# Attention hops of a two-layer graph network: step distances, orders and waits of three engines rearranged

**Profiler page.** How to read it: one execution, slowest core, us unless ns; L and a number is a source line. 1 busy time by engine, 2 the same in 40 slices (tenths; PEclk the granted TensorE clock), 3 DMA queues, 4 the chain that set the end, 5 groups by cost and what they waited for, 6 DMA issues and landing times. The chain is left out here.

```text
span 9275.3 us, 246972 instructions
## 1 busy us (share of the span) xinstructions
PE 7186.9 (77%) x47197; PEld 5404.1 (58%) x47197; DVE 6261.3 (68%) x27819; ACT 6207.4 (67%) x15860; POOL 6396.1 (69%) x6756
## 2 busy tenths in 40 slices
PE   3677777776699999999997777777776777777775
PEld 2555555555466666666665555556664655655564
DVE  5788888886666666666666666666665666666666
ACT  0588888887456655565655777777775777777774
POOL 4777777776366666666665777777775777777774
PEclk8677777777799999999998999999998999999998
DMA  3222222223377777777775666666666666666665
GB/s 79 53 54 54 54 54 53 54 54 54 95 204 204 208 201 201 202 207 202 207 195 161 184 184 184 183 184 183 184 184 135 189 185 184 183 185 183 185 183 121
DMA packets 1390850, 1403.18 MB, mean 151 GB/s; under 512 B 239511, under 2 KB 1066680, under 8 KB 1390136
## 3 DMA queue, kind: packets, MB, share of 16 engines
q1 hardware_dynamic: 1173398, 951.42, 33.7%
q0 software_dynamic: 216064, 444.28, 21.7%
q10 hardware_dynamic: 876, 2.56, 0.1%
HBM read 888.87 MB, written 183.76 MB: 116 GB/s over the span
## 5 line engine op out<-in xcount | busy, mean ns | idle before, releaser
L622 POOL DMA_INDIRECT tails<-node_rows,idx x4992 | 4711.7, 944 | 2022.2 <-issue 1538.2
L1778 DVE SCALAR_TENSOR_TENSOR acc<-acc,fade,banks 128x129 f32 x4992 | 1721.1, 345 | 1260.1 <-PE banks L1863 875.7
L1863 PE MATMUL banks<-rt,weight_t 128*128 128x129 f32 x9984 | 1423.4, 285 | 758.8 <-DVE acc L1778 729.1
L622 POOL DMA_INDIRECT l_rows<-in_x_dram,l_idx x1664 | 1592.9, 957 | 531.2 <-issue 471.8
L1863 PEld LDWEIGHTS banks<-rt,weight_t 128*128 128x128 f32 x9984 | 1225.9, 193 | 996.8 <-issue 985.6
L1871 ACT ACTIVATE weight_t<-banks 128x512 f32<-128x512 f32 x1248 | 745.4, 597 | 1509.1 <-PE banks L1850 1381.7
L1891 ACT ACTIVATE weight<-att,low 128x128 f32<-128x128 f32 x4992 | 1590.9, 396 | 17.3 <-DVE low L1814 12.5
L1796 DVE TENSOR_TENSOR rt<-banks,tails 128x512 f32<-128x512 f32 x1248 | 862.2, 691 | 938.5 <-DMA tails<-node_rows,idx 688.7
L1843 PE MATMUL banks<-right,window 128*128 128x128 f32 x9984 | 1403.3, 285 | 0.3 <-DVE tile_low L1784 0.2
L1784 DVE CUSTOM_DVE_ANT_0 att<-banks,mask 128x128 f32<-128x128 f32 x4992 | 1237.5, 285 | 128.7 <-PE banks L1843 124.1
L1854 PE MATMUL banks<-rtt,k_sb 128*128 128x512 f32 x2496 | 1313.3, 609 | 1.4 <-ACT rtt L1878 1.4
(11 more groups left out here) (314 smaller groups left out, 9343.0 us busy)
## 6 DMA issues: line engine op xcount, KB each, us to landing
window<-qt SPq DMA_DIRECT2D x4992, 64.0 KB
rel<-rel_kept SPq DMA_DIRECT2D x832, 256.0 KB
rows_in<-tile_rows SPq DMA_DIRECT2D x416, 256.0 KB
rel_kept<-rel SPq DMA_DIRECT2D x416, 256.0 KB
mask<-mask_kept SPq DMA_DIRECT2D x832, 128.0 KB
tails<-node_rows,idx POOLq DMA_INDIRECT x4992
mask_kept<-mask SPq DMA_DIRECT2D x416, 128.0 KB
l_rows<-in_x_dram,l_idx POOLq DMA_INDIRECT x1664
```

The source lines that it names most:

```text
L622: e.indirect_dma_start(out=rows[:, g, t, :], out_offset=None, in_=of, in_offset=bass.IndirectOffsetOnAxis(ap=idx[:, b, first + t:first + t ...
L1778: e.scalar_tensor_tensor(to, to, fade[:, g2, t:t + 1], bank[b_acc + t // 2][:, t % 2 * WIDE:t % 2 * WIDE + WIDE], ALU.mult, ALU.add).then_ ...
L1863: mm = e.matmul(bank[b_acc + t // 2][:, t % 2 * WIDE:t % 2 * WIDE + WIDE], weight_t[:, s.slot(4, 2), t, :], rt[:, s.slot(4, UNROLL), t, :] ...
```

**Starting point.**

| | us |
|---|---|
| median of 3 runs (lowest, highest) | 9271.26 (9247.32, 9277.55) |
| the profiled execution's own time | 9277.25 |
| its span in the trace | 9275.3 |

**Reference program.**

```python
for _ in range(3):
    h, t = agg[head], agg[tail]
    left = h @ q_w
    right = jnp.tanh(rel * t @ k_w)              # rel = edge_emb[edge_type]
    att = jnp.sum(left * right, axis=1)
    seg_max = jax.ops.segment_max(att, head, num_segments=n)
    e = jnp.exp(att - seg_max[head])
    w = e / jax.ops.segment_sum(e, head, num_segments=n)[head]
    summed = jax.ops.segment_sum(w[:, None] * rel * t, head, num_segments=n)
    agg = summed / jnp.maximum(cnt, 1.0)[:, None]     # cnt: edges of each head
    agg = agg / jnp.maximum(jnp.linalg.norm(agg, axis=1, keepdims=True), 1e-12)
    out = out + agg + entity_emb
x = _layernorm(x + out)
```

**Change tried.** Lags and orders of the operations on TensorE, VectorE and ScalarE are set anew, one set for hop 0 and one for hops 1 and 2. The four accumulator updates of a group stand together, no longer interleaved with the product and the four minima. The products rt, the masks and the running minima get rings of eight (before: four); rt and mask move into the memory of `agg`, which is idle while a hop's groups run. With the longer rings several waits go away. SyncE loads the windows (and masks in hops 1 and 2) two iterations later. GpSimd's own program is not touched.

```diff
-                mask = tensor(ctx, f"mask{hop}", [P, UNROLL, GROUP, P], BF16)
-                rt = tensor(ctx, f"rt{hop}", [P, UNROLL, GROUP, WIDE])
+                spare = agg[:, :, :].rearrange("p t d -> p (t d)")
...
+                rt = spare[:, 0:rt_words].rearrange("p (u t w) -> p u t w", u=RING, t=GROUP)
...
-                    if s.live(5):
-                        q = load_sections(s, mybir.EngineType.DVE, at_wide, (z.sections - 1) * WIDE, 5)
-                        s.wait_ge((s_acc, done(5)), (s_fade, done(5)), (s_taken, lambda i: GROUP * (i - 5)))
-                    update(0)
...
-                        s.wait_ge(here, (sp_tail[g8], ring_count(1, RING, 16 * GROUP)), (s_acc, done(1 + UNROLL)))
-                        e.tensor_tensor(rt[:, g4, :, 0:z.D], of, tails[:, g8, :, :], ALU.mult).then_inc(s_rt.h, 1)
-                    update(1)
...
-                    least_of(0)
-                    least_of(1)
-                    update(2)
-                    least_of(2)
-                    least_of(3)
-                    update(3)
+                def update(s, lag):
+                    if s.live(lag):
+                        e, g2 = s.e, s.slot(lag, 2)
+                        q = load_sections(s, mybir.EngineType.DVE, at_wide, (z.sections - 1) * WIDE, lag)
+                        s.wait_ge((s_acc, done(lag)), (s_taken, done(lag + 1, GROUP)))
+                        for t in range(GROUP):
                             if t:
-                                s.wait_ge((s_taken, lambda i: GROUP * (i - 5) + t))
+                                s.wait_ge((s_taken, lambda i: GROUP * (i - lag) + t))
                             to = acc[:, bass.ds(q[t], WIDE)]
                             e.scalar_tensor_tensor(to, to, fade[:, g2, t:t + 1], bank[b_acc + t // 2][:, t % 2 * WIDE:t % 2 * WIDE + WIDE],
                                                    ALU.mult, ALU.add).then_inc(s_taken.h, 1)
...
+                def product(s, lag):
+                    if s.live(lag):
+                        g8 = s.slot(lag, RING)
+                        of = bank[b_rel + s.slot(lag, 2)][:, :].rearrange("p (t d) -> p t d", d=z.D)
+                        s.wait_ge((s_rel if first else s_copied, done(lag)), (sp_tail[g8], ring_count(lag, RING, 16 * GROUP)))
+                        s.e.tensor_tensor(rt[:, g8, :, 0:z.D], of, tails[:, g8, :, :], ALU.mult).then_inc(s_rt.h, 1)
...
+                def vector_hop(s):
+                    if first:
+                        product(s, 2)
+                        types(s, 0)
+                        running(s, 5)
+                        falling(s, 5)
+                        update(s, 7)
+                        least(s, 4)
+                    else:
+                        product(s, 0)
+                        update(s, 7)
+                        falling(s, 4)
+                        least(s, 3)
+                        running(s, 3)
...
+                def attend(s, lag):
+                    if s.live(lag):
+                        g2, g4 = s.slot(lag, 2), s.slot(lag, UNROLL)
+                        s.wait_ge((s_min, done(lag + 1, GROUP)), (s_th, done(lag)), (s_win[g4], ring_count(lag, UNROLL, windows)))
...
+                def weigh(s, lag):
+                    if s.live(lag):
+                        s.wait_ge((s_ets, done(lag)), (s_taken, lambda i: GROUP * (i - lag) - 2))
+                        for t in range(GROUP):
+                            if t == 2:
+                                s.wait_ge((s_taken, done(lag + 1, GROUP)))
...
                 def tensor_hop(s):
...
+                    if first:
+                        attend(s, 4)
+                        turn_products(s, 2)
+                        keys(s, 3)
+                        relate(s, 0)
+                        turn_weights(s, 5)
+                        weigh(s, 6)
+                    else:
+                        turn_products(s, 0)
+                        weigh(s, 6)
+                        keys(s, 1)
+                        turn_weights(s, 4)
+                        attend(s, 2)
...
                 def scalar_hop(s):
...
+                    scalar_idx(s, others, idx, s_rt, 2)
+                    if first:
+                        tanh(s, 3)
+                        fading(s, 5)
+                        copy_products(s, 2)
+                        copy_relations(s, 1)
+                        exponents(s, 4)
+                        copy_weights(s, 5)
+                    else:
+                        copy_relations(s, 0)
+                        tanh(s, 4)
+                        fading(s, 7)
+                        copy_weights(s, 7)
+                        exponents(s, 5)
+                        copy_products(s, 2)
```

More of the change, by code:

```diff
@@ L652, in first_idx, with scalar_idx, load_sections @@
                 e.activation(idx[:, b, :], others[:, b * BATCH * GROUP:(b + 1) * BATCH * GROUP], ACT.Copy).then_inc(s_copy_idx.h, 1)
[L654 to L658, removed]
+        def scalar_idx(s, others, idx, s_free, lag=0):
+            if s.i > lag and s.live(lag) and (s.i - lag) % BATCH == 0:
+                s.wait_ge((s_free, done(lag + 1)))
+                s.e.activation(idx[:, ((s.i - lag) // BATCH - 1) % (RING // BATCH), :],
+                               others[:, bass.ds(s.at(lambda i: GROUP * (i - lag + RING - BATCH)), BATCH * GROUP)], ACT.Copy)\
                     .then_inc(s_copy_idx.h, 1)
-        def load_sections(s, e_type, at_section, most, lag):
+        def load_sections(s, e_type, at_section, most, lag, first=0, count=GROUP):
             _, values = nc.values_load_multi_w_load_instructions(
-                at_section[0:1, bass.ds(s.at(lambda i: GROUP * (i - lag)), GROUP)], engines=[e_type],
+                at_section[0:1, bass.ds(s.at(lambda i: GROUP * (i - lag) + first), count)], engines=[e_type],
                 min_val=0, max_val=most, skip_runtime_bounds_check_because="a count of sections")
@@ L1736, in gnn_two_layers @@
                 tile_low = tensor(ctx, f"tile_low{hop}", [P, 2, GROUP])
-                low = tensor(ctx, f"low{hop}", [P, UNROLL, GROUP + 1])
+                low = tensor(ctx, f"low{hop}", [P, RING, GROUP + 1])
                 fall = tensor(ctx, f"fall{hop}", [P, 2, GROUP])
@@ L1745, in gnn_two_layers @@
                 square = qt[:, :].rearrange("p (t d) -> p t d", d=z.D)
+                windows = 16 * GROUP if first else 16 * (GROUP + 1)
                 def sync_hop(s):
@@ L1756, in sync_hop @@
                         else:
[L1757 to L1760, removed]
+                            of = kept(rel_kept, s, 0)
+                            s.wait_ge((s_rt, done(UNROLL)), apart=True)
@@ new lines, in sync_hop @@
+                            s.e.dma_start(rel[:, g4, :], of).then_inc(s_row[g4].h, 16)
+                    if s.live(2):
+                        g4, g8 = s.slot(2, UNROLL), s.slot(2, RING)
+                        q = load_sections(s, mybir.EngineType.SP, at_column, (z.sections - 1) * P, 2)
+                        if not first:
+                            of = kept(mask_kept, s, 2)
+                            s.wait_ge((s_min, done(2 + UNROLL, GROUP)), apart=True)
+                            s.e.dma_start(mask[:, g8, :, :].rearrange("p t q -> p (t q)"), of).then_inc(s_win[g4].h, 16)
+                        s.wait_ge((s_att, done(2 + UNROLL)))
@@ L1761, in sync_hop @@
                         for t in range(GROUP):
                             s.e.dma_start(window[:, g4, t, :], qt[:, bass.ds(q[t], P)]).then_inc(s_win[g4].h, 16)
[L1763 to L1767, removed]
@@ L1769, in vector_hop @@
-                def vector_hop(s):
-                    e = s.e
-                    def update(t):
-                        if s.live(5):
-                            g2 = s.slot(5, 2)
+                    if first and s.live(5):
+                        g4, g8 = s.slot(5, UNROLL), s.slot(5, RING)
+                        rel_to, mask_to = kept(rel_kept, s, 5), kept(mask_kept, s, 5)
+                        s.wait_ge((s_copied, done(5)), (s_oht, done(5)))
+                        s.e.dma_start(rel_to, rel[:, g4, :]).then_inc(s_keep[g4].h, 16)
+                        s.e.dma_start(mask_to, mask[:, g8, :, :].rearrange("p t q -> p (t q)")).then_inc(s_keep[g4].h, 16)
@@ L1797, in vector_hop @@
-                    update(1)
-                    if s.live(3):
-                        s.wait_ge((s_att, done(3)), apart=True)
-                    least_of(0)
-                    least_of(1)
-                    update(2)
-                    least_of(2)
-                    least_of(3)
-                    update(3)
[L1806 to L1814, removed]
-                            .then_inc(s_low.h, 1)
[L1816 to L1819, removed]
-                            .then_inc(s_oht.h, 1)
@@ L1821, in vector_hop @@
[L1821 to L1828, removed]
@@ L1830, in tensor_hop @@
-                def tensor_hop(s):
```

(169 more changed lines are left out.)

13 lines of the change are left out of this document (2 added, 11 removed).

**Estimate beforehand.** It took GpSimd's gathers to bound hops 1 and 2, and VectorE's stops to slow hop 0. 300 us won in hop 0, less 30 for unhidden stops and 15 for drains, gave 9015 us, 8 in 10 between 8920 and 9210.

**Effect.** Run time went down by 2.9%.

Eight runs of the changed kernel have a median of 9001.7 us (8995.03 to 9004.23), eight of the kernel before 9271.5 us (9247.32 to 9284.48): a ratio of 0.9711, 95% interval 0.9701 to 0.9722. The profiled execution has a span of 9011.9 us. The runs further down were each timed beside the kernel before, so its median differs a little from one to the next (9259.25 to 9271.5 us).

What follows compares the result with a forecast made beforehand.

Steps and rivals of the forecast that it cites:

- The pace of hops 1 and 2: Hops 1 and 2: GpSimd's gathers set the pace, 1.25 us each, 4.99 us a group; nothing is won there.
- The size of the gain in hop 0: Hop 0: a group falls from 5.84 to about 5.1 us, 416 x 0.7 = 300 us less.
- VectorE's stops are what costs hop 0: Hop 0: VectorE stands still about 43 times in 1000 us, 122.2 us in all, and TensorE then waits for the product.
- the new distances let the stops fall into slack: Hop 0: products well ahead and updates behind mostly absorb stops under 3 us; 30 us taken off for those not fully hidden.
- The drains: Ends of the three hops: longer distance from product to update, seven groups instead of four, costs 15 us in all.
- The other side: Hops 1 and 2: TensorE waits every group, 4.99 becomes 5.4 us, 340 us more, ending near 9350 us; slower given 0.09.

Runs made afterwards that it cites:

- one program: The kernel before with 90 small VectorE memsets ahead of hop 0's groups and 28 more ahead of hop 1's: 9045.68 us against 9263.23 us, ratio 0.976.

**Why the prediction was right, and by which step it was wrong.**

**The main cause.** The kernel became faster mainly because VectorE's loop of hop 0 no longer stops once per turn to have its instructions loaded. It does not stop because its code lies at another place (51 instructions earlier) and is 24 instructions shorter, not because of the order in which the work is done; by the rule on pages below, the new place alone would be enough (worked out, not run). The new order adds the smaller part. With the old order and only 90 idle memsets ahead of it, the kernel took 9088.58 us instead of 9259.25, and with 28 more ahead of hop 1, 9045.68 us. With the new order and the stops put back into hop 0 by 75 memsets, it took 9208.14 us instead of 9001.7. The four cases, by the time from the first to the last gather of hop 0:

| hop 0's gathers, us | with the stops | without |
|---|---|---|
| old order | 2415.5 | 2190.1 |
| new order | 2307.4 | 2126.8 |

Of the 288.7 us won in hop 0, 225.4 come with the stops gone in the old order, and the new order adds 63.3. Taken the other way round, the new order wins 108.1 us with the stops in place, and their going 180.6.

So the forecast of 9015 us, near the 9001.7 measured, owes much to luck. It counted on the stops being hidden; they were not, they left hop 0 by the accident of where the code fell. With them back, the same order took 9208.14 us, 2 us inside the upper end of the stated range (9210).

**What the stops are.** The kernel before has gaps of 4.39 to 6.07 us before a turn's first operation (21 of them from 3000 to 4000 us), with no releaser, in the one hop in which the instruction queue moved 216 packets (1.77 MB) in 2000 us. Wherever the gap appeared in a hop of the six further programs, the queue moved five packets of 8.2 KB a turn with it; wherever it was absent, next to none. All VectorE loops of the three hops fit one rule, and one program was laid out by it in advance: a loop stops when it touches four pages of 128 instructions and runs through when it touches three. The Trainium skill, "Runtime: NRT & Kernel Launch", section "Instruction fetch mechanics", says that a taken branch whose target is not in the engine's current window of two blocks must wait for a fetch. The traces agree with that mechanism: a gap and five packets, once per turn. Its block of 16 KiB, 256 instructions, does not fit here: no offset explains the loops with it, pages of 128 instructions do, and the packets have 8.2 KB.

**The pace of hops 1 and 2: right.** The prediction said that GpSimd's gathers set it and nothing is won there. GpSimd issued 802 in 1000 us of hop 2 before and 800 after; the gathers of hops 1 and 2 took 2077.1 and 2078.0 us before, 2081.2 and 2080.7 us after.

**The size of the gain in hop 0: right.** It gave 5.84 to about 5.1 us a group; measured were 5.07. Forecast were 300 us (416 times 0.7 is 291), less 30 for stops that are not hidden; measured were 288.7. The mechanism behind that number did not hold, as said below.

**That VectorE's stops are what costs hop 0: right, but counted wrongly.** It read 43 stops of 2.8 us, two per turn. They were one of about 5 us per turn (21 in the 1000 us) and 22 short ones under 1.4 us. The mean of a line of waits mixed two kinds; the timeline, with the gaps 47 us apart, tells them apart. The stop of 8.64 us that it named as an example is the one at the end of the loop (407 of the hop's 416 products came before it), the longest of the hop; inside the loop none was over 6.1 us.

**That the new distances let the stops fall into slack: wrong in hop 0.** The prediction held that a stop of VectorE would cost little once products stand well ahead of their use and updates well behind; on this step the sum stood, with 30 us for what is not hidden. With the stops put back, the changed kernel's hop 0 lost 180.6 us, and its 50 stops are 182.6 us together, so next to nothing was hidden (old order: 249.9 us of stops cost 225.4). For example, a turn took 44.2 us from one stop to the next (3008.74 to 3052.98) where eight groups of 5.07 us take 40.6, so a stop of 3.2 us cost 3.7. The prediction went by averages of VectorE alone (4.5 us of work in 4.99), which hide that TensorE has next to no slack there. In the changed kernel TensorE is busy 995.06 of 1000 us of hop 0 at full clock and 830.58 of 1000 us of hop 1:

```profile
3000.00:4000.00 1000.00, 995.06 (x6710) 739.91 (x6709) 782.72 (x3753) 718.06 (x1874) 747.62 (x789) 1.00 0.84 233
5000.00:6000.00 1000.00, 830.58 (x5199) 654.48 (x5198) 705.71 (x3392) 701.93 (x1900) 756.04 (x801) 0.94 0.68 185
```

(stretch, its length, busy us of TensorE, its weight loads, VectorE, ScalarE and GpSimd with the number of instructions, then the granted clock, the DMA share and GB/s.) The program makes the windows' product of each group wait for the minima of the group before from VectorE, in one and the same bank. With the stops put back TensorE waits 63.6 us in 1000 for the product, 22 times, and GpSimd in turn 120.7 us for TensorE, 7.3 without the stops. From this I conclude that TensorE cannot catch up what it loses by waiting; no run gave TensorE less work, so that is argued and not shown. The clock adds to it: behind a stop, in which TensorE had stood idle, the granted clock was 0.50 of full speed, the 1.2 GHz level, for some us, and then 1.00 until the next one. How much of the 3.7 us is the clock's was not taken apart; over all of hop 0 the granted clock was 0.95 with the stops and 0.99 without.

```profile
3020.00:3040.00 20.00, 19.95 (x141) 15.04 (x140) 15.11 (x74) 14.26 (x38) 15.12 (x17) 1.00 0.78 227
3040.00:3060.00 20.00, 17.07 (x98) 11.86 (x97) 12.69 (x63) 12.10 (x32) 13.01 (x14) 0.86 0.79 222
```

```profile
3010.00:3013.00 3.00, 3.00 (x10) 1.07 (x8) 1.93 (x9) 2.52 (x8) 1.65 (x2) 0.50 0.72 233
3013.50:3048.00 34.50, 34.45 (x241) 25.99 (x241) 26.07 (x127) 25.32 (x65) 25.41 (x27) 1.00 0.73 210
```

(The changed kernel with the stops put back, the same columns; stops end at 3008.74 and 3052.98.)

**It holds in hop 1.** There TensorE is busy 830.58 of 1000 us, with the stops and a granted clock of 0.94, and the gathers have the pace. In the old order the stops cost hop 1 46.9 us (2124.0 against 2077.1), in the new one nothing (2081.2 us with them, 2082.3 without). Idle time of TensorE alone does not do it: in the old order it was busy 802.95 of 1000 us there and the stops still cost that much, so in hop 1 the new order and distances do what was forecast. The changed kernel has its stops in hop 1, so this is worth some 45 us to it: the old order with its stops in hop 1 alone takes 9088.58 us, the old order with none 9045.68, the new order with them in hop 1 9001.7.

**The drains: small, as said, and below the forecast.** Forecast were 15 us more for the ends of three hops; from hop 0 to hop 1, from there to hop 2 and at the end it is -7.6, +3.5 and +10.2 us, 6.1 in all.

**The other side: did not happen.** That TensorE would wait in every group of hops 1 and 2 and lift 4.99 to 5.4 us a group: a group takes 5.0 us.

**What stays open.** The 63.3 us of the new order in hop 0 without stops were not taken apart. With updates and minima interleaved again hop 0 took 2126.3 us, so it is not the updates' being together. In the old order without stops VectorE still waits 92.6 us for the weighted sums, 45.1 for the windows' product, 35.6 for the relation rows and 27.6 for rows loaded by DMA in 1000 us; in the new order none of the first three waits is in the trace, and 1.7 us of the fourth. That this is the new lags' and orders' doing is read from there, not shown by a run; rings, waits and SyncE's later loads changed too. Nor did any run tell the loop's new place from its new length.

**What to carry to other kernels.**

A gap of some us with no releaser, once per turn of a loop, is a matter of code: look at the instruction queue in that stretch and at where the loop lies. Before a new order of work is credited with a gain, shift the old kernel's code by some idle instructions and time it again; here that alone gave 63% of it (170.7 of 269.8 us), 81% with the second shift (217.6). A stop was hidden here only where the engine that waits for it had idle time of its own and the work stood far enough apart, so look for slack at the busiest engine of that stage, not at the one that stops.

**What the runs showed of the hardware.**

- A VectorE loop of 299 to 354 instructions that touched four pages of 128 instructions moved five packets of 8.2 KB on the instruction queue each turn and stopped for 2.6 to 6.1 us (8.64 us once, at a loop's end); one that touched three did neither. Of 18 loops in six programs 5 stopped and 13 did not. By that rule a loop of 354 instructions has 31 of 128 places without the stop, one of 330 has 55, one of 299 has 86, and a loop of at most 257 has no place with it: worked out, not run.
- 153 memsets of 128x1, 59 ns each, cost 6.6 us of 9001.7 (9008.3 us), 9.0 us being their own time.
- After a stop of VectorE in which TensorE stood idle for 2.8 us, the granted clock was 0.50 from 3010 to 3013 us and 1.00 from 3013.5 to 3048 us (the changed kernel with the stops put back).
